# Moving the turn, norm and routing of node tiles 15 to 19 to earlier edge groups in a fused graph layer

### What is the reference?

```python
def reference(x, src, dst, ...):
    xn = _layernorm(x)
    # graph branch
    norm = dinv[src] * dinv[dst]
    h = xn @ gW.T
    out = segment_sum(norm[:, None] * h[src], dst)          # sum over edges
    gnn = relu(layer_norm(out + gb, ggamma, gbeta))
    # mixer branch: attention over features, then a two-layer MLP with gelu
    mix = _L0_mix_ref(xn)
    x = x + gnn + mix
    # experts
    xt = _layernorm(x)
    probs = softmax(xt @ Wr + br)
    top_p, top_idx = top_k(probs, 2)
    xn = layernorm(xt)
    y_e = gelu((xn * ln_g[e] + ln_b[e]) @ W1[e] + b1[e]) @ W2[e] + b2[e]
    return x + sum over the two experts of weight * y_e
```

### What was edited?

The turns of tiles 15 to 19 move from steps 45 to 47 to steps 41 to 43, the norm of chunk 3 (tiles 15 to 19) from step 47 to 45, and its route from step 49 to 47. The norm and route of chunk 2 (tiles 10 to 14) move by one step, from 39 and 42 to 38 and 41. Steps 50 to 53 stay. The limits at which a group must have moved on become (41, 19) and (43, 20) instead of (45, 20); each limit is two small VectorE operations in the preparation.

```diff
     TURNED = {16: (0, 1), 17: (2, 3), 18: (4, 5), 19: (6, 7), 32: (8, 9), 36: (10, 11), 37: (12, 13), 38: (14,),
-              45: (15, 16), 46: (17, 18), 47: (19,), 50: (20, 21, 22), 52: (23, 24)}
-    LIMITS = ((16, 6), (19, 8), (32, 10), (36, 15), (45, 20), (50, 23))
-    NORMED = {25: 0, 33: 1, 39: 2, 47: 3, 50: 4, 52: 5}
-    ROUTED = {28: 0, 36: 1, 42: 2, 49: 3, 51: 4, 53: 5}
+              41: (15, 16), 42: (17, 18), 43: (19,), 50: (20, 21, 22), 52: (23, 24)}
+    LIMITS = ((16, 6), (19, 8), (32, 10), (36, 15), (41, 19), (43, 20), (50, 23))
+    NORMED = {25: 0, 33: 1, 38: 2, 45: 3, 50: 4, 52: 5}
+    ROUTED = {28: 0, 36: 1, 41: 2, 47: 3, 51: 4, 53: 5}
```

### Where does the old version spend its time?

The page is one execution under the profiler, slowest core; times in us unless marked ns, Lnnn a source line. Parts: engine busy times, 40 slices in busy tenths (PEclk is TensorE's granted clock), DMA queues, the critical chain, the costliest instruction groups (busy, mean ns, idle before and its releaser), DMA issues.

```text
span 1177.4 us, 25538 instructions
## 1 busy us (share of the span) xinstructions
PE 873.2 (74%) x7703; PEld 709.1 (60%) x7704; DVE 663.6 (56%) x1698; ACT 386.2 (33%) x976; POOL 581.7 (49%) x539
## 2 busy tenths in 40 slices
PE   5884654679756699599595641399999989999993
PEld 5883532446545478477484431277777777777782
DVE  5882434546554847746747447755555555555551
ACT  1250133122222333423331220044554455444551
POOL 0006777777777777777767200123334334433321
PEclk9997965778978779779788755599999999999997
DMA  8124777777659443444536242113323322332324
GB/s 201 73 73 129 283 253 234 249 240 239 192 163 332 135 133 117 145 118 117 153 92 244 83 156 108 30 37 58 57 54 58 59 57 54 57 59 56 53 45 128
DMA packets 91193, 150.76 MB, mean 128 GB/s; under 512 B 25190, under 2 KB 65213, under 8 KB 91070
## 3 DMA queue, kind: packets, MB, share of 16 engines
q0 software_dynamic: 30720, 69.24, 23.6%
q1 hardware_dynamic: 59808, 80.30, 20.6%
q10 hardware_dynamic: 606, 0.45, 0.2%
HBM read 115.87 MB, written 37.28 MB: 130 GB/s over the span
## 4 chain that ended last, share of the span: by engine, by line
PE 50%; DVE 15%; POOL 15%; issue 9%; ACT 5%; DMA 3%; DVEq 0%; POOLq 0%; ACTq 0%
PE bank L1091 16%; POOL wall L599 15%; PE bank L1103 12%; PE bank L977 4%; PE bank L898 4%; PE bank L987 3%; PE bank L843 2%; PE bank L1072 2%; DMA xtile<-in_x 2%; PE bank L1031 2%; PE bank L1007 2%; PE bank L988 1%; DVE xn L1596 1%; PE bank L1032 1%; DVE acc L1445 1%
## 5 line engine op out<-in xcount | busy, mean ns | idle before, releaser
L599 POOL DMA_INDIRECT wall<-h_table,wall x416 | 430.7, 1035 | 159.2 <-issue 153.1
L1091 PE MATMUL bank<-acc,wall 128*128 128x128 f16 x2688 | 340.1, 223 | 0.5 <-issue 0.4
L1103 PE MATMUL bank<-wall,acc 128*128 x1344 | 324.3, 276 | 2.8 <-DVE acc L1644 2.2
L1091 PEld LDWEIGHTS bank<-acc,wall 128*128 x2688 | 221.0, 97 | 45.8 <-issue 1.2
L616 POOL DMA_INDIRECT y_sum<-acc,dest_i x56 | 89.4, 1596 | 229.2 <-DVE acc L1653 150.1
L898 PE MATMUL bank<-wall 128*128 128x256 f16 x832 | 127.7, 320 | 88.7 <-DVE wall L1322 51.7
L813 ACT ACTIVATE acc<-bank,acc 128x128 f32<-128x128 f32 x448 | 121.9, 383 | 183.9 <-PE bank L1091 183.6
L898 PEld LDWEIGHTS bank<-wall 128*128 128x128 f16 x832 | 91.8, 114 | 120.3 <-issue 58.8
L1103 PEld LDWEIGHTS bank<-wall,acc 128*128 128x128 f16 x1344 | 130.5, 97 | 9.4 <-issue 3.6
L1331 DVE SCALAR_TENSOR_TENSOR acc<-bank,mhi,acc 128x256 f32 x52 | 25.1, 483 | 177.6 <-PE bank L898 144.0
L609 POOL DMA_INDIRECT xn<-x_rows,take_i x56 | 59.3, 1059 | 128.0 <-DVE take_i L1615 112.1
(11 more groups left out here) (295 smaller groups left out, 1172.2 us busy)
## 6 DMA issues: line engine op xcount, KB each, us to landing
wall<-in_L_ffn_W SPq DMA_DIRECT2D x32, 512.0 KB, 6.4
w_pair<-wall SPq DMA_DIRECT2D x32, 512.0 KB, 3.2
wall<-w_pair SPq DMA_DIRECT2D x16, 1024.0 KB, 12.1
acc<-in_L_ffn_b SPq DMA_DIRECT2D x56, 128.0 KB, 2.9
wall<-h_table,wall POOLq DMA_INDIRECT x416
h_table<-wall SPq DMA_DIRECT2D x5, 640.0 KB, 4.8
out_x<-y_sum SPq DMA_DIRECT2D x1, 3125.0 KB, 12.1
xtile<-in_x SPq DMA_DIRECT2D x24, 128.0 KB
```

What stands on the lines that cost most here:

```text
L599: g.indirect_dma_start(ring[:, g_ % SLOTS * GT + j, :], None, table, bass.IndirectOffsetOnAxis(ap=src_i[:, e:e + 1].bitcast(U32), axis=0)) ...
L1091: ins = mm(bank[2 * a + m // 4][:, m % 4 * P:(m % 4 + 1) * P], pairs[:, e, k, wh, m * P:(m + 1) * P], xeT[a][xh][:, k * P:(k + 1) * P], st ...
L1103: ins = mm(bank[4 + a][:, 0:D], h_pair[a][xh][:, m * P:(m + 1) * P], pairs[:, e, K + m * D // BLK, wh, m * D % BLK:m * D % BLK + D], start ...
```

### How fast was the old version?

| what | value |
|---|---|
| median of 3 runs | 1179.04 us |
| profiled execution, its own time | 1179.34 us |
| profiled execution, span | 1177.4 us |
| mean granted TensorE clock | 0.856 |
| TensorE matmul busy | 873.2 us (74%) |
| VectorE busy | 663.6 us (56%) |
| GpSimd busy | 581.7 us (49%) |
| ScalarE busy | 386.2 us (33%) |
| chain that ended last | PE 50%, DVE 15%, POOL 15%, issue 9%, ACT 5%, DMA 3% |

### What was predicted before the run?

The prediction took waits through TensorE, VectorE and ScalarE, not the gathers, as the bound between 480 and 710 us. Norm 3 earlier (-3 us) and two more groups (+10 us) gave +7 us, 1186 us, range 1175 to 1193 us.

### What happened to the run time?

Slower: a run takes 0.87% more time than it did.

The change makes the kernel slower by just under 1%: 1185.42 us median of 7 runs (1180.04 to 1190.36) against 1177.46 us median of 7 runs of the kernel before taken beside them. The two medians lie 8.0 us apart; the ratio, which is not formed from these medians, is 1.0087, 95% interval 1.0058 to 1.0115, or +10.2 us of 1177.46 us. The profiled execution took 1190.36 us with a span of 1188.4 us, the slowest of its seven runs; that of before took 1179.34 us.

A forecast was written before the change was run, and what follows sets the result against it.

The forecast's parts named there:

- two edge groups: After norm 3: groups 47 to 50 follow instead of 49 and 50 with route 3, two more than before.
- Work on a chain that is not bound by gathers: Between 480 and 710 us waits run through TensorE, VectorE and ScalarE; moved work counts only without idle time there.
- GpSimd was ahead and its stalls off the path: GpSimd is ahead, up to the four ring slots, and stalls a few us more, off the path.
- The turns cost 9 us in the mixer steps: Steps 41 to 43: two two-tile turns of 3.4 us and a half to a whole one, 8.5 to 10 us.
- Norm 3 starts 3 us earlier: After the last mixer addition: norm 3 follows at once, saving 12.2 us less 9 us of turns, 3 us.
- norm 2 and route 2 only shift, with nothing saved: Norm and route of chunk 2: they shift by a step and save nothing.
- Two more groups cost 10 us: After norm 3: two more groups loop through VectorE and cost 8.6 to 11.4 us, say 10.
- 4.3 to 5.7 us for one group: Group loop through VectorE: 4.3 us at the high clock, about 1.4 us more where the sum takes 3.27 us.
- charged the low clock to the added sums alone: Added groups after norm 3: about 1.4 us more each where the sum takes 3.27 us.

### Why was the prediction right in its number, and which of its steps were not?

**The outcome.** Forecast was +7 us, 1186 us, with the reason that what norm 3 gains by starting earlier is owed again to two edge groups that come after it. Measured was 1185.42 us and a ratio of 1.0087 (1.0058 to 1.0115), +10.2 us. The time agrees better than the difference, since the 7 us were added to a median of 3 runs (1179.04 us) that came down to 1177.46 us over 7. In the two traces the stretch from the sum of step 39 to the sum of step 51 grew from 121.2 to 131.2 us.

**The main cause.** The turns of tiles 15 to 19 left the steps in which they had covered TensorE's waits on VectorE, and went to mixer steps in which TensorE had no time to spare. Beside an edge group at the end of the loop TensorE has nothing else to do: each sum waits until VectorE has added the last window and made the next one-hots, 2.4 us, and then runs wholly or in part at the low clock, its 16 products in 2.82 to 3.57 us instead of the 1.91 us at the high clock. What shows it is a swap on VectorE from step 46 on, one-hots first and the addition after: the changed kernel then took 1174.23 us, 0.9988 of before (0.9954 to 1.0021), while the same swap in the kernel before gave 1173.13 us, 0.9989. With the waits gone, the two tables of steps cost the same within these intervals; in the one profile of each, the stretch from the sum of step 39 to the sum of step 51 took 120.6 us in the changed kernel and 118.4 us in the other.

**Work on a chain that is not bound by gathers.** The prediction held that GpSimd was ahead and its stalls off the path. They grew from 6.1 to 11.0 us in total, and the sums of groups 49 and 50 waited on VectorE, not on a gather. This held for the change. The gathers were not far behind: with norm 3 and route 3 put back, and with the swap on VectorE in the kernel before, the sum of group 48 waited 2.5 us for its gather.

**The turns cost 9 us in the mixer steps.** Right in kind, a little low: 3.4 and 2.3 us for two of them, as forecast, and 4.5 us (583.41 to 587.92 us) for the one in step 41, where route 2 stands right behind the turn and waits for its addition on VectorE. Together 10.2 us. With the turns moved alone the mixer steps took 81.0 instead of 73.2 us, 7.8 us more, and the kernel 1184.96 us, ratio 1.0077 (1.0041 to 1.0113).

**Norm 3 starts 3 us earlier.** It started 4.9 us earlier (630.37 against 635.30 us), or 5.8 us earlier counted from the sum of step 39, although the turns cost more than thought. The step that failed is the sentence that norm 2 and route 2 only shift, with nothing saved. Moved alone by one step, they made the kernel faster: 1171.97 us, ratio 0.9973 (0.9949 to 0.9998), with 69.8 instead of 73.2 us for the mixer steps. The rows show where: with that step alone, the wait behind norm 2 fell from 11.95 to 10.54 us, and the 36 mixer products behind it took 2.17 us at a granted clock of 1.00 instead of 4.00 us at 0.50. In the changed kernel they took 2.17 us too.

**Two more groups cost 10 us.** They took 11.15 us (658.96 to 670.11 us), 2.4 us of wait and 2.8 to 3.5 us of sum each. This held: 2.4 us of wait and a sum at either clock is what the prediction's 4.3 to 5.7 us for one group were made of.

**What the sum left out.** Route 3 with its sum took 11.88 instead of 9.59 us, and the last turns with theirs 10.89 instead of 8.70 us, 4.5 us together for the same work. The granted clock of these two stretches was 0.64 and 0.57, against 0.85 and 0.80 before. The prediction charged the low clock to the added sums alone, not to what stands around them. This omission and the missed gain at norm 2 (-3.4 us) nearly cancel, so by luck the number came out better than its steps. The low clock in route 3 does not need the moved jobs: with the swap on VectorE in the kernel before, where no job moved, route 3 with its sum took 11.72 us at a granted clock of 0.65. With norm 3 and route 3 put back it took 12.0 us, with the turns alone moved 9.5 us. Each is one execution, and what decides between the two stays open.

In the changed kernel the first sum behind norm 3 took 3.57 us, and TensorE had been idle 15.70 us ahead of it; the sums of the last mixer steps, 1.91 to 1.92 us each, stood behind a busy TensorE. The Trainium skill says in "TensorE: Matmul & The Clock Gate", in the section "Part 1: The HAM clock gate", that "the default state is throttled, and activity releases the throttle"; the trace agrees, with a granted clock of 1.00 from 627 to 631 us, while the mixer ends, and 0.66 from 629.53 to 647.08 us, across the idle time of norm 3. Idle time is not all there is to it: the next sum took 3.53 us with no wait ahead of it, right behind route 3.

The swap works by program order alone: the addition stood ahead of the one-hots on VectorE and held them up. The same page of the Trainium skill, in the section on the array's architectural detail, calls VectorE's queue strict FIFO; the trace agrees, since the exchange of these two jobs took the 2.4 us waits of the changed kernel to zero.

**What stays open.** By the ratio over all runs the turns alone cost +9.0 us (interval 4.8 to 13.3 us), by their one profile +4.4 us; the profile was of the fastest of ten executions. Every stretch here is read from one execution of a kernel, while the runs of the kernel before spread over 8.7 us and those of the changed one over 10.3 us. How the price divides between the 2.4 us waits and the low clock was not settled: filling TensorE's idle time with extra products shortened the stretch from the sum of group 47 to that of group 51 from 33.9 to 28.5 us, but the filling ahead of it was some 10 us too long, and the kernel took 1192.13 us, median of 4 runs.

### What carries over to other kernels?

A job that seems to lengthen the tail may be what fills its engine's waits there: before moving it, look at what the engine would do in its place, and whether the new place has idle time at all. Where a loop passes between two engines, look first at the order of work on the engine that answers: here two jobs exchanged on VectorE were worth 11 us on the changed schedule and 1 us, within the noise, on the old one, where one sum then waited for its gather instead. And price a stretch at the clock that it will have with the new idle time around it, and its neighbours too.

### What did the runs show of the hardware?

The clock fell back in the middle of route 3, although TensorE's records fill 11.28 of the 11.88 us. Two f32 products with 8 moving columns (four records, as below) took 0.61 us and then 1.02 us, in the timeline of PE of the kernel after, 510 to 725 us:

```profile
654.09 0.61 PE L1031 MATMUL bank<-wr_s,x2T 128*128 128x8 f32 x4
...
656.01 1.02 PE L1031 MATMUL bank<-wr_s,x2T 128*128 128x8 f32 x4
```

In the kernel before they stayed at 0.61 us through all of route 3. Each f32 product counts as two matmul records: 60 products of 128x256 gave 120 records and 26.07 us at a clock of 1.00, 0.43 us each, where an f16 product of the same shape in a group sum takes 1.91 / 16 = 0.12 us.
